# Another order of work at the seam between a quantised feed-forward part and the second attention

### What does this kernel compute?

```python
x = x + tanh(g_xattn[0]) * L0_xattn(layernorm(x), ctx)   # cross attention, 16 heads, 77 keys, then an MLP
x = x + tanh(g_ffn[0])   * L0_ffn(layernorm(x))          # quantised gated feed-forward
x = x + tanh(g_xattn[1]) * L1_xattn(layernorm(x), ctx)   # cross attention, then @ Wo
x = x + tanh(g_ffn[1])   * L1_ffn(layernorm(x))          # mixture of 8 experts, top 2

def L0_ffn(x):      # fp4_linear rounds both factors to an FP4 grid in blocks of 16
    gate = fp4_linear(x, w_gate)                          # 256 -> 704
    y = fp4_linear(x, w_up)
    return fp4_linear(silu(gate) * y, w_down)             # 704 -> 256

def L1_xattn(x, context):
    q, k, v = x @ Wq, context @ Wk, context @ Wv          # 16 heads of 16
    attn = softmax(q @ k.T * scale)                       # over 77 keys
    return (attn @ v) @ Wo
```

### Which lines change?

On VectorE the low part of query pair 0 comes ahead of the rounding of hidden tile 15, and the residual of tile 15 comes one attention step later. On ScalarE a one-column Silu and a one-column Exp are issued ahead of need; the last iteration of the loop is written out, with the low evictions of tile 14 and `q_high(0)` ahead of `f_hmag(15)`, and the exponentials of tile 0 between the evictions of tile 15. On TensorE the transposes of hidden tile 15 come ahead of query pair 1, and its down projection comes after step 0 of the attention. In `attention` the calls of ScalarE that are now made outside are skipped.

```diff
 # VectorE
+                if t == TILES - 1:
+                    _, q_low = attention(1, -1, -1)
+                    q_low(0, 0)
                 f_hround(t, t % 2)
                 if t == TILES - 2:
                     x_low, _ = attention(1, -2, -2)
                     x_low(0)
-                if t == TILES - 1:
-                    _, q_low = attention(1, -1, -1)
-                    q_low(0, 0)
...
-            attention(1, -1, 1)
+            attention(1, -1, 2)
             f_residual(15)
             wait(dve, fs_["res"], 16)
             moments(15)
             aggregate(2, first=EARLY)

-            attention(1, 1)
+            attention(1, 2)
 # ScalarE, attention.step: exp(0) and q_high(1) are left out for n = 1
-                    if 0 <= t < TILES:
+                    if 0 <= t < TILES and not (n and t == 0):
                         exp(t, t % 2, 0)
...
-                    if 0 <= now < TILES and now % 2 == 0:
+                    if 0 <= now < TILES and now % 2 == 0 and not (n and t == 0):
                         q_high(now // 2, now // 2 % 2)
...
+                return normalise, x_high, q_high, exp
 # ScalarE
             w_highs(12, 13)
+            act.activation(gates[:, 1:2], eps_col[:, 0:1], ACT.Silu)
             f_xhigh(0, 0)
...
-            for t in range(TILES):
+            for t in range(TILES - 1):
                 f_step(t)
                 if t == TILES - 3:
                     attention(1, -4, -3)
                 if t == TILES - 2:
-                    attention(1, -3, -2)
-            attention(1, -2, 0)
-            f_hidden(15, 1)
+                    normalise, x_high, q_high, exp = attention(1, -3, -2)
+            act.activation(gates[:, 0:1], eps_col[:, 0:1], ACT.Exp)
+            wait(act, fs_["down"], 13)
+            f_evict(14, 0, fs_["ht"], fhT_hi, fs_["hthi"])
+            q_high(0, 0)
+            f_evict(14, 0, fs_["hl"], fhT_lo, fs_["htlo"])
+            f_hmag(15)
+            normalise(1)
+            x_high(1)
+            wait(act, fs_["down"], 14)
+            f_evict(15, 1, fs_["ht"], fhT_hi, fs_["hthi"])
+            exp(0, 0, 0)
+            q_high(1, 1)
+            exp(0, 0, 1)
+            f_evict(15, 1, fs_["hl"], fhT_lo, fs_["htlo"])
             attention(1, 0)
 # TensorE
             query = attention(1, -1, 0)
+            f_h_transpose(15, 1)
             query(1)
-            f_h_transpose(15, 1)
             for g in range(2):
                 f_hlow(15, 1, g)
+            attention(1, 0, 1)
             f_down(15, 1)

-            attention(1, 0)
+            attention(1, 1)
```

More of the change, by code:

```diff
@@ L1390, in f_evict @@
                     ins.then_inc(done, 1)
[L1392 to L1396, removed]
             def f_step(t):
```

### What does the profiler show before the change?

One profiled execution on the slowest core, in us unless ns is written; L12 is line 12 of the kernel. 1 busy time (PEld: TensorE's weight loads), 2 busy tenths in 40 slices (PEclk: granted clock), 3 DMA queues, 4 the chain that ended last, 5 costly groups with the idle time before them and its releaser, 6 DMA issues.

```text
span 680.7 us, 15506 instructions
## 1 busy us (share of the span) xinstructions
PE 583.3 (86%) x5569; PEld 523.7 (77%) x5569; DVE 506.2 (74%) x1061; ACT 354.6 (52%) x905; POOL 309.4 (45%) x314
## 2 busy tenths in 40 slices
PE   6568999989998999999978999986828999999940
PEld 4258999879987888888867999975825999999940
DVE  6758888759958999999766889876595555555538
ACT  3645677655755455544436677652313555555520
POOL 3837787748731000010014788892404555555420
PEclk9568999989989999999979999998558999999985
DMA  8060000000000000000500000002912222222229
GB/s 227 27 197 2 2 2 2 3 1 1 1 1 1 1 0 1 1 1 1 180 7 1 2 3 2 2 2 65 369 64 55 71 79 78 73 77 78 65 85 323
DMA packets 27731, 36.69 MB, mean 54 GB/s; under 512 B 4156, under 2 KB 22397, under 8 KB 27530
## 3 DMA queue, kind: packets, MB, share of 16 engines
q1 hardware_dynamic: 23914, 25.48, 11.6%
q0 software_dynamic: 3744, 10.23, 4.8%
HBM read 26.39 MB, written 9.31 MB: 52 GB/s over the span
## 4 chain that ended last, share of the span: by engine, by line
PE 58%; DVE 25%; POOL 5%; issue 5%; ACT 4%; DMA 2%; SPq 1%; POOLq 1%; DVEq 0%; ACTq 0%
PE ps L1537 13%; PE ps L1539 12%; PE ps L1538 12%; PE ps L1660 5%; PE ps L1643 5%; PE ps L1985 2%; DVE fhs L746 2%; DVE fh L802 2%; DVE x_sb L1010 2%; PE ps L1927 2%; DVE fha L762 2%; DVE fh L763 1%; DVE fha L761 1%; PE ps L1667 1%; PE ps L1962 1%
## 5 line engine op out<-in xcount | busy, mean ns | idle before, releaser
L1082 POOL TENSOR_TENSOR p_lo<-prob,p_hi 128x616 f16<-128x616 f32 x64 | 87.2, 1362 | 3.9
L1045 POOL TENSOR_TENSOR rstd<-mv,eps_col 128x4 f32<-128x4 f32 (+4 forms) x12 | 2.4, 199 | 157.4 <-DVE mv L542 157.4
L1076 POOL CAST p_hi<-prob 128x616 f16<-128x616 f32 x64 | 44.6, 697 | 46.4 <-ACT prob L1269 46.3
L1176 POOL DMA_INDIRECT y_rows<-rn,dst_row x39 | 38.7, 992 | 55.8 <-DVE rn L991 55.8
L531 DVE CAST ehT_hi<-ehid 128x512 fp32r<-128x512 f32 x39 | 16.7, 428 | 61.6 <-ACT ehid L1514 61.6
L1269 ACT ACTIVATE prob<-prob 128x616 f32<-128x616 f32 x64 | 45.9, 718 | 28.3 <-DVE prob L655 28.2
L1277 ACT ACTIVATE pT<-ps 128x512 f32<-128x512 f32 (+1 forms) x96 | 46.7, 521 | 24.2 <-PE ps L1643 24.1
L655 DVE TENSOR_TENSOR prob<-ps,smax 128x308 f32<-128x308 f32 x128 | 55.3, 473 | 2.2
L1172 POOL DMA_INDIRECT rn<-x_rows,src_row x39 | 39.7, 1018 | 35.5 <-DVE dst_row L956 23.9
L1500 ACT ACTIVATE eh<-ps 128x512 f32<-128x512 f32 x39 | 23.3, 597 | 55.3 <-PE ps L1539 55.2
L650 DVE TENSOR_REDUCE smax<-ps 128x8 f32<-128x616 f32 x64 | 50.5, 789 | 0.4 <-PE ps L1539 0.4
(11 more groups left out here) (320 smaller groups left out, 2080.9 us busy)
## 6 DMA issues: line engine op xcount, KB each, us to landing
el_w<-in_L_ffn_W_dram SPq DMA_DIRECT2D x16, 512.0 KB, 8.0
eh_w<-y_rows SPq DMA_DIRECT2D x16, 256.0 KB, 5.8
x_sb<-in_x_dram SPq DMA_DIRECT2D x4, 512.0 KB, 7.9
x_rows<-rn SPq DMA_DIRECT2D x4, 512.0 KB, 8.7
out_dram<-x_sb SPq DMA_DIRECT2D x16, 128.0 KB, 3.9
stage<-in_L_xattn_W_dram SPq DMA_DIRECT2D x2, 512.0 KB, 4.2
eb<-in_L_ffn_b_dram SPq DMA_DIRECT2D x1, 1024.0 KB, 9.3
w<-in_L_ffn_w_down_dram SPq DMA_DIRECT2D x1, 704.0 KB, 9.6
```

The source lines that it names most:

```text
L1076: pool.tensor_copy(p_hi[:, t % 2, c], prob[:, t % 2, c]).then_inc(s["hi"], 1)
L1082: pool.tensor_tensor(p_lo[:, t % 2, c], prob[:, t % 2, c], p_hi[:, t % 2, c], ALU.subtract).then_inc(s["lo"], 1)
```

### How fast was the old version?

| what | value |
|---|---|
| time, median of 3 runs (lowest, highest) | 683.42 us (681.47, 683.44) |
| the profiled execution: its time, its span | 682.46 us, 680.7 us |
| busy: TensorE, VectorE, ScalarE, GpSimd | 86%, 74%, 52%, 45% of the span |
| mean granted TensorE clock | 0.92 of full speed |
| last step of the quantised part and first of attention | about 346 to 372 us |
| one score tile half on VectorE | maximum 0.79 us (L650), then two subtractions of 0.47 us (L655) |
| ScalarE's function table loads | 3 of 1.28 us: at its start, before the first Silu (208.28 us), before the first exponential of the second attention (363.10 us) |

### What was predicted before the run?

Waits in program order, no full engine, bound the seam; after the change VectorE sets the pace. About 5.0 us of gain, less 1 us for a fallen clock, gave 679.3 us, range 677.0 to 682.2 us.

### Faster or slower?

Change in run time: -1.0%.

The changed kernel took 675.12 us (median of 6 runs, 673.37 to 676.10) against 682.31 us before (median of 6, 678.73 to 683.44): ratio 0.990, 95% interval 0.9874 to 0.9927. The profiled execution took 675.48 us with a span of 673.7 us, 7.0 us less than the profiled execution before.

What follows compares the result with a forecast made beforehand.

Steps and rivals of the forecast that it cites:

- a fallen clock: At the seam: 1 us taken off the gain, because TensorE still idles about 1.7 us for VectorE's queries of pair 1.
- the low evictions of tile 14 sat behind a wait that was not theirs: ScalarE, before tile 14's down projection: its start moves from 350.79 to near 349.15 us, probably at full clock, ending near 351.7.
- VectorE's query half: VectorE, at the rounding of tile 15: the moved query half fills a wait, at no cost.
- The early Silu load: ScalarE: the load moves into an idle stretch, but the first Silu waited for TensorE anyway; worth nothing now.
- the exponentials and the projection of tile 15: Start of second attention: first transposes near 361.1 us, tile 15 projected near 363.6, before 368.63; about 5.0 us reaches the end.
- The early table load: ScalarE, before the change: the first exponential waits behind tile 15's evictions and a table load of 1.28 us.
- that the scores of tile 1 wait for query pair 1: TensorE, second attention: scores of tile 1 follow VectorE's low part of query pair 1 (358.6 us), ending near 360.5 us.
- The sum: VectorE from tile 15 rounded (353.0 us): 0.9, 0.7, 2 x 1.7 and 0.7 give 358.6; then scores, transposes, projection to 363.6.
- the 1.7 us of idleness: TensorE at the seam after the change: still idles about 1.7 us for VectorE's queries of pair 1.
- The slower end that was feared: Attention's early steps: tile 15's late residual holds up the first values, clock at half for 5 us; 685.8 us, slower 0.03.

### Why was the prediction right in direction and wrong in size?

The prediction was 679.3 us (677.0 to 682.2): about 5.0 us of gain at the seam, less 1 us for a fallen clock. Measured: 675.12 us, outside the range. The forecast counted from 683.42 us, the median of three runs; six runs give 682.31 us. So the distance of 4.2 us is 1.1 us of starting point and 3.1 us of gain: about 4.1 us forecast, 7.2 us measured. Adding its terms again gives 358.7 us for the low part of query pair 1 where the prediction has 358.6 us, and 679.4 us where it has 679.3 us: slips of 0.1 us.

**The main cause.** The kernel is faster because TensorE's waits at the seam between quantised part and second attention, made by the order of ScalarE's and its own program, are mostly gone (5.4 us of them between 347 and 373 us before, 1.7 us after), and with them a fall of its clock. From the magnitudes of hidden tile 15 to the attention's first values it takes 16.15 us instead of 22.27 us: 6.1 of the 7.0 us between the two profiles. Taking the low evictions of tile 14 and the first query half ahead of the magnitudes of tile 15, alone on the old kernel, gave 2.9 us in time (679.36 against 682.29 us) and 3.27 us in the trace; all the rest of the change without this gave 3.4 us (678.85 us) and 2.77 us in the trace. Part of the gain depends on where the clock falls: in a second profile of the old kernel it had fallen one step earlier, and the seam took 20.32 us. Against that profile, at full clock in both seams, the changed kernel's seam is 4.2 us shorter, so this much is the order.

**Right: the low evictions of tile 14 sat behind a wait that was not theirs.** The down projection of tile 14 waits 0.44 us instead of 2.29 us and keeps the full clock (granted 1.00 against 0.50 from 352 to 356 us). Filling the old wait with nine unused matmuls, with no order changed, shortened the seam by 1.96 us (and the time by 2.1 us, 680.17 against 682.29 us); so 1.96 us of this part is the clock and 1.31 us the order. VectorE's query half, moved ahead of the rounding, cost nothing, as forecast: the rounding ends 3.58 us behind the start of the magnitudes, before 3.56 us. The early Silu load, held for worth nothing, shows no gain either: the magnitudes of tile 14 start at 338.62 to 339.21 us in the four profiles with it and at 338.03 to 340.20 us in the four without; it was not tried by itself.

**Right, with its size off: the exponentials and the projection of tile 15.** The prediction placed the end of that projection at 363.6 us; it is at 363.11 us, in an execution that entered the seam 0.4 us later. The gain at this point, 368.63 us before, is thus 5.9 us, not 5.0. That it reaches the end was right: from the first values to the router both kernels take the same (98.81 and 98.83 us). With the projection put back ahead of the scores of tile 1 the kernel took 678.65 us, 3.5 us more than the changed one, and the seam is 2.76 us longer, half of it by the clock, which falls while TensorE waits 2.24 us. The early table load, which the prediction counted among what held up the first exponential, is worth 0.48 us in the new order.

**Wrong, the step that failed: that the scores of tile 1 wait for query pair 1.** The sum let them begin when the low part of query pair 1 was ready (358.6 us). VectorE keeps that time almost (358.71 us, entered 0.4 us later), but nothing there waits for it: tile 1 belongs to pair 0, whose low part is ready at 350.46 us. The scores start at 357.06 us, straight behind TensorE's work before them, and the 1.7 us of idleness that the prediction foresaw ahead of them did not exist. What holds the first transposes is a chain that the sum did not have: VectorE's subtraction for tile 0 (done at 356.51 us), the exponential (356.55 us), then GpSimd's p_hi, p_lo (1.37 us) and second p_hi, ready at 360.12 us. TensorE waits 0.84 us for it. So of the 1.9 us by which the scores come earlier than in the sum, 0.9 us reaches this point.

**Wrong: the microsecond taken off for a fallen clock.** It rested on that idleness. The clock stayed at 1.00 from 346 to 370 us. This 1.0 us and the 0.9 us above are 1.9 of the 3.1 us by which the gain was too small. The remaining 1.2 us has about the size of the router's difference below, but was not traced to it.

**Missed: the router, 1.63 us of the profiled difference.** The same code, from the first normalised row to the copy of the logits, took 20.57 us in the profile before and 18.94 us after. In the slower case the clock falls to 0.50 at about 472 us, in the logits matmuls, and stays there, and VectorE waits for TensorE; in the changed kernel it falls earlier, in the warm-up matmuls before the router (3.17 us for seven instead of 1.68 us), and is back at 1.00 from 466 to 468 us for the first logits; VectorE does not wait for TensorE there. This is not the change's doing as such: the old kernel profiled again took 19.02 us, and the kernel with only tile 14's part moved took 20.57 us. The forecast had nothing for it; with one profile per kernel it looks like a gain.

**The slower end that was feared** (the residual of tile 15 holding up the first values, at half clock) did not come: the residual is written at 363.70 us and the first values start at 366.04 us. Its price (685.8 us) had been given without a working.

**What stays open.** How often the clock falls where in unprofiled runs. The old kernel's timed runs spread over 677.37 to 686.1 us, the changed one's over 673.37 to 676.1 us. Of the 38 runs of the old kernel beside the experiments, 17 have a mean granted clock of 0.917 to 0.922 and a median of 682.4 us, and 9 have 0.925 to 0.936 and 679.8 us; the first profile (0.920, 682.46 us) is like the former, the second (0.933, 680.02 us) like the latter. The other 12 (0.939 to 0.951) lie between 679.99 and 686.1 us. That fits a fall at changing places, but where it fell in those runs was not seen. Whether the router's 1.6 us belongs to the 7.2 us between the medians was not settled. That `f_h_transpose(15)` went ahead of query pair 1 was not tried by itself.

### What carries over to other kernels?

Where stages meet, look for the eviction that stands behind an unrelated wait of its engine: its consumer pays the wait and may pay again in clock (here 1.96 us behind a wait of 2.29 us). Then ask of every consumer which pair or buffer it really needs, since one wrong dependency in a hand walk both shifts the sum and invents idleness. And profile the old kernel twice before a difference in a stage that nobody touched is explained.

### What did the runs show of the hardware that was not expected?

- The granted clock of the same kernel falls at different places in two executions: at the seam 0.50 from 350 to 356 us in one, and 0.66 from 344 to 349 us with 1.00 from 350 to 356 us in the other. The seam took 22.27 and 20.32 us. The Trainium skill, "TensorE: Matmul & The Clock Gate", section "What's actually happening", calls the number of matmuls at the low clock "run-variable" for one kernel at its start; in these two profiles the place of the low clock changes in the middle of one.
- The same idle gap of TensorE can end with or without a fall. In both profiles with a wait of 2.29 us and in the one with a wait of 2.24 us the clock fell, each time inside the gap (in the first, granted 0.50 from 349.5 us on, with TensorE idle from 348.50 to 350.79 us). Behind the gap of 1.48 us that ends at about 344 to 346 us, which all these kernels share, it fell in two profiles and stayed in the other six.
- With the early Exp left out, the ACT_TABLE_LOAD did not wait for the input of its exponential: it started at 355.25 us, 0.01 us after ScalarE was free and 0.76 us before that input was ready, and 0.48 of its 1.28 us landed on the path.
